# A state-space mixer on one core: the row sums of squares moved from POOL to ACT, PE and DVE, and the split weights stored in the first batch and read back in the second

## The chip, the cores and the metric

One NeuronCore of a Trainium2 chip. The time is device time in microseconds of one launch. The engines are PE (TensorE), ACT (ScalarE), DVE (VectorE), POOL (GpSimd) and SP (SyncE), which issues every DMA of this kernel; 16 DMA engines move the bytes.

## What is computed

Two macaron layers over 2 batches of 512 tokens of 256 channels. Only the last layer's mixer is touched by the change; the reference of it, cut:

```python
zxbcdt = hidden_states @ W_in
z = zxbcdt[..., :D_INNER]                       # D_INNER = 64 heads * 64 = 4096
xbc = _causal_conv1d(zxbcdt[..., D_INNER:...], conv_w, conv_b)   # 4 taps, then silu
x, Bm, Cm = ...
dt = softplus(dt + dt_bias)
y = _ssd(x, dt, A, Bm, Cm, CHUNK) + D * x       # chunks of 128 tokens
yg = y * silu(z)
rms = rsqrt(mean(yg * yg, axis=-1) + EPS)       # over the 4096 channels
return (yg * rms * norm_w) @ W_out
```

## The kernel before, in words

Six stages run one after the other, with a barrier between them: feed-forward (0, 2, 3, 5), attention (1) and the mixer (4). The mixer takes channels in tiles of 128 (CT = 32 tiles a batch), with the channels on the partitions and the 512 tokens of a batch along the free dimension. Two tiles are a pair, and a **turn** handles the front part of one pair (A and B: projections, convolution, weights of the scan) and the back part of the pair before (a_ and b_: scan products, gate, output product). There are 16 turns a batch (0 to 15, 16 to 31) and a last half turn; turns(...) gives them to every engine in the same order, most of them in a hardware loop, turns 0, 15, 16, 17, 31 and the half turn written out. All order between engines is by semaphores; a semaphore "m_..." counts tiles.

One turn on each engine, by the names of the helpers:

- PE: project_x(A), the six products w * x of split weights and split activations (L1182); differences(A, 0) (L1201, L1202); inter(a_) (L1218); differences(A, 1); intra(a_) (L1228); project_x(B); differences(B, 0); project_z(A); differences(B, 1); inter(b_), intra(b_); product(a_) (L1237); turn_x(A) (L1209, transposes); project_z(B); turn_x(B); product(b_).
- ACT: last_tap(A) (L1312), exponentials (L1318), decays(a_) (L1323), decays(b_), last_tap(B), exponentials, scale_out (L1330), keep_high(A + 2) (L1304: the high part WH of the next pair's weights), a table load, silu_x (L1337) and silu_z (L1342) of A and B with keep_turned (L1348) between, keep_high(B + 2), a table load.
- DVE: tap 1 to 3 of A (L1466), decay(a_) (L1495), skip(a_) (L1502), weights (L1474), both (L1508), gate (L1516, which writes YG), the taps of B, the back part of b_, weigh (L1485).
- POOL: add_squares(a_): YQ = YG * YG (L1427) and YA += YQ (L1429); keep_low(A + 2) (L1409: the low part WL = weights - WH); add_squares(b_); keep_low(B + 2).
- SP: the weights of the tile two further on into WZX (L945), one load for A and one for B; the decay rows CSE, one load per tile (L988), which repeats 2 rows of DRAM over 64 partitions each and waits for decays to have read the buffer; the differences (L950, L951); the output weights (L993).

WH and WL have two slots, one for A and one for B: `WH, WL = [v[:, :, 0:DK * 2 * P]... for v in (HH, HL)]`. The weights of all 32 tiles are loaded and split in both batches. At the end of a batch (close), PE sums YA over its 128 partitions with a column of ones (L1286), DVE and POOL make the factor of each token from it, and DVE adds the scaled output into X. The sizes that matter here:

```python
YQ = ma.take(SEQ)
YA = ma.take(2, SEQ)
WZX = ma.take(2, DK, 2 * P)     # 2 slots of 256 KB
CSE = ma.take(2, SEQ)
```

Of the kernel before, what the change touches and what calls it, by code (L numbers as in the profile page):

```python
# [90 lines left out]
def macaron(nc, a, stages=6):  # L91
    ctx = ExitStack()
    with ctx:
# [38 lines left out]

        csm = nc.dram_tensor("cs_split", [BATCH, 2, CT, 2, SEQ], fp32, kind="Internal").ap()
# [101 lines left out]
        YQ = ma.take(SEQ)  # L235
        YA = ma.take(2, SEQ)
# [621 lines left out]
        def att_sync(sp):  # L858
# [21 lines left out]
            "scalar": ["m_cv", "m_xs", "m_sz", "m_e", "m_wos", "m_wh", "m_xk"],  # L880
            "vector": ["m_c1", "m_c2", "m_conv", "m_t1", "m_t2", "m_t3", "m_yg", "m_xw"],
            "pool": ["m_sq", "m_ya", "m_wl"],
# [35 lines left out]
        def turns(eng, step, close):  # L918

            step(Turn(eng, 0), 0, None)  # L920
            with eng.Fori(0, PAIR - 2) as k:
                step(Turn(eng, k + 1), 0, 0)
# [12 lines left out]
        def mix_sync(sp):  # L935
# [38 lines left out]
            def step(t, front, back, more=True, opening=False):  # L974
# [4 lines left out]
                def next_zx(par):  # L979
                    sp.wait_ge(sem("m_wl"), t.at(par))  # L980
                    if isinstance(t.g, int):
                        load_zx(par, (2 * t.g + 2 + par) % UNITS)
                    else:
                        load_zx(par, t.tile(b, 2 + par))
# [11 lines left out]
                if more:  # L996
                    next_zx(0)
                load_cse(0)
                load_cse(1)
                if more:  # L1000
                    next_zx(1)
                    sp.wait_ge(sem("m_d"), t.head(B, 1))
                    if isinstance(t.g, int):
                        after = t.g + 1
                        load_differences(after // PAIR, 2 * (after % PAIR))
                    else:
                        load_differences(b, t.tile(b, 2))
                load_wo(0)
                load_wo(1)

# [160 lines left out]
        def mix_tensor(pe):  # L1171
# [3 lines left out]
            def step(t, front, back, more=True, opening=False):  # L1175
# [11 lines left out]
                def project_x(u):  # L1187
                    pe.wait_ge(sem("m_wl"), t.at(u))
                    pe.wait_ge(sem("m_conv"), t.at(u - 1))
                    project(u % 2, BX, P).then_inc(sem("m_x"), 1)  # L1190
# [21 lines left out]
                def inter(u):  # L1212
                    pe.wait_ge(sem("m_xw"), t.at(u))
                    pe.wait_ge(sem("m_t1"), t.at(u - 1))
                    for dst in (1, 2, 3):
# [25 lines left out]

                def clear():
# [11 lines left out]
                if opening:  # L1254
                    close(0)
                    pe.wait_ge(sem("mix_ms"), 1)
# [21 lines left out]
                if bk:  # L1278
                    product(b_)

            def close(b):

                pe.wait_ge(sem("m_ya"), (b + 1) * UNITS + CREDIT)
                pe.wait_ge(sem("m_t2"), (b + 1) * UNITS + CREDIT)
                for c in range(CHUNKS):
                    mm = pe.matmul(ps[:, BPY, c:c + 1], YA[:, b, c * P:(c + 1) * P], ones[:, 0:1], start=True, stop=True)  # L1286
                mm.then_inc(sem("mix_ss"), 1)

            turns(pe, step, close)

        def mix_scalar(act):
# [7 lines left out]
            def step(t, front, back, more=True, opening=False):  # L1299
                def keep_high(u):  # L1300

                    act.wait_ge(sem(f"zx_loaded{u % 2}"), t.loads(u // 2))
                    act.wait_ge(sem("m_z"), t.at(u - 2))
                    act.activation(WH[:, u % 2, :, :], WZX[:, u % 2, :, :], ACT.Copy).then_inc(sem("m_wh"), 1)  # L1304
# [44 lines left out]

                fr, bk = front is not None, back is not None  # L1350
# [13 lines left out]
                if bk:  # L1364
                    scale_out(a_)
                    scale_out(b_)
                if not fr:
                    return
                if more:
                    keep_high(A + 2)  # L1370
# [7 lines left out]
                if more:  # L1378
                    keep_high(B + 2)
                act.activation(warm[:, 1:2], ones[:, 0:1], ACT.Exp)  # L1380
# [3 lines left out]
        def mix_pool(pool):  # L1384
# [38 lines left out]
            def step(t, front, back, more=True, opening=False):  # L1423
                def add_squares(u):
                    pool.wait_ge(sem("m_yg"), t.at(u))
                    pool.wait_ge(sem("m_ya"), t.at(u - 1))
                    pool.tensor_tensor(YQ, YG[:, u % 2, :], YG[:, u % 2, :], ALU.mult).then_inc(sem("m_sq"), 1)  # L1427
                    pool.wait_ge(sem("m_sq"), t.at(u))
                    pool.tensor_tensor(YA[:, back, :], YA[:, back, :], YQ, ALU.add).then_inc(sem("m_ya"), 1)  # L1429

                if opening:
                    close(0)
                if back is not None:
                    add_squares(a_)
                if more:
                    keep_low(t, A + 2)
                if back is not None:
                    add_squares(b_)
                if more:
# [4 lines left out]
        def mix_vector(dve):  # L1444
            dve.wait_ge(sem("prep_done"), 2)

            def close(b):

                dve.wait_ge(sem("mix_ss"), b + 1)
                dve.tensor_scalar(ssq[:, 0:CHUNKS], ps[:, BPY, 0:CHUNKS], 1.0 / INNER, LN_EPS, ALU.mult,  # L1450
# [10 lines left out]
            def step(t, front, back, more=True, opening=False):  # L1461
# [29 lines left out]
                def decay(u):  # L1491

                    dve.wait_ge(sem("m_pi"), t.at(u))
                    dve.wait_ge(sem("m_e"), t.at(u))
# [290 lines left out]
```

## Time and profile before

| | |
|---|---|
| three runs | 1135.85, 1136.58 (median), 1138.73 us |
| the profiled execution | 1135.94 us, of which the span of its instructions is 1133.9 us |
| the mixer's turns within the span | from about 447 to 1062 us |
| busy share of the span | PE 74%, DVE 82%, ACT 52%, POOL 42% |
| DMA | 56.32 MB, mean 50 GB/s |

### The profile page before, as it was taken

The page shows a single profiled execution, that of the slowest core. Times are in us where ns is not written, and L with a number is a line of the kernel's source. Part 1 is how long each engine was busy: PE and PEld are TensorE (multiplying, and loading weights), DVE is VectorE, ACT ScalarE, POOL GpSimd, SP SyncE. Part 2 cuts the span into 40 slices and gives each one's busy share as a digit, 9 for nine tenths or more (in the row PEclk, how much of TensorE's full clock was granted, in tenths as well). Part 3 has the DMA queues.
Part 4 walks back from the last instruction along what each step waited for, and adds up shares of the span by engine and source line. Part 5 has one row for each costly group of instructions (what it writes and reads, how often), then busy time and mean ns, then how long its engine had stood idle before and what let it go on. Part 6 is the DMA issues. An engine that isn't in the chain of part 4 may idle for free. (4 is left out here: it accounts for less than half of the span.)

```text
span 1133.9 us, 17595 instructions
## 1 busy us (share of the span) xinstructions
PE 840.8 (74%) x4916; PEld 663.0 (58%) x4952; DVE 926.9 (82%) x1324; ACT 585.6 (52%) x960; POOL 476.7 (42%) x384
## 2 busy tenths in 40 slices
PE   4743312316859673899999999998999999999695
PEld 3632211215658543677777777777777777777585
DVE  5978998917975555799999999998999999999654
ACT  3522211103436254667676767676767676767173
POOL 2424366342436521234343434353434343434364
PEclk9966555558969876999999999999999999999898
DMA  5010001011000102212121212121212121311001
GB/s 181 1 47 0 10 0 28 9 28 56 0 1 1 37 1 73 78 55 89 54 89 54 88 58 84 56 88 54 89 55 87 60 82 54 88 54 61 1 1 37
DMA packets 53724, 56.32 MB, mean 50 GB/s; under 512 B 20480, under 2 KB 35584, under 8 KB 53568
## 3 DMA queue, kind: packets, MB, share of 16 engines
q1 hardware_dynamic: 53696, 55.98, 16.2%
q8 instruction: 14, 0.23, 0.1%
q14 instruction: 14, 0.11, 0.0%
HBM read 52.56 MB, written 3.41 MB: 49 GB/s over the span
## 5 line engine op out<-in xcount | busy, mean ns | idle before, releaser
L1427 POOL TENSOR_TENSOR arena<-arena 128x512 f32<-128x512 f32 x64 | 77.5, 1211 | 334.5 <-DVE arena L1516 334.5
L1466 DVE SCALAR_TENSOR_TENSOR arena<-ps,arena 128x511 f32<-128x511 f32 (+2 forms) x192 | 143.2, 746 | 48.3 <-ACT arena L1312 37.1
L1485 DVE TENSOR_TENSOR arena<-arena 128x384 f32<-128x384 f32 (+2 forms) x192 | 155.1, 873 | 3.9 <-ACT arena L1348 3.1
L1182 PE MATMUL ps<-XH,HH 128*128 128x512 f32 x256 | 112.8, 440 | 23.4 <-DVE arena L1466 19.8
L1474 DVE TENSOR_TENSOR arena<-arena 128x512 f32<-128x512 f32 x128 | 126.0, 985 | 0.5 <-PE ps L1228 0.5
L1237 PE MATMUL ps<-arena 128*128 128x256 f32 x512 | 124.4, 385 | 1.3 <-DVE arena L1516 1.3
L1409 POOL TENSOR_TENSOR HL<-arena,HH 128x512 fp32r<-128x512 f32 x64 | 85.5, 1337 | 54.5 <-ACT HH L1295 39.8
L419 PE MATMUL ps<-XH,ring 128*128 128x512 f32 x224 | 90.1, 402 | 17.2 <-DVE arena L513 14.4
L1312 ACT ACTIVATE arena<-ps,arena 128x512 f32<-128x512 f32 x64 | 49.9, 779 | 101.5 <-PE ps L1182 99.4
L1237 PEld LDWEIGHTS ps<-arena 128*128 128x128 f32 x512 | 91.7, 189 | 17.6 <-issue 5.3
L1182 PE MATMUL ps<-XL,HH 128*128 128x512 f32 x256 | 101.3, 396 | 0.0
L1182 PE MATMUL ps<-XH,HL 128*128 128x512 f32 x256 | 100.9, 394 | 0.0
L1218 PEld LDWEIGHTS ps<-arena 128*128 128x128 f32 x768 | 95.5, 191 | 5.4 <-DVE arena L1485 1.0
L1218 PE MATMUL ps<-arena 128*128 128x128 f32 x768 | 96.1, 275 | 0.6 <-DVE arena L1485 0.6
L1429 POOL TENSOR_TENSOR arena<-arena 128x512 f32<-128x512 f32 x64 | 93.9, 1467 | 5.0
L1318 ACT ACTIVATE arena<-ps 128x512 f32<-128x512 f32 x128 | 76.0, 594 | 35.7 <-PE ps L1202 35.6
L419 PE MATMUL ps<-XL,ring 128*128 128x512 f32 x224 | 88.6, 395 | 0.0
L1202 PE MATMUL ps<-DM,ring 128*128 128x512 f32 x128 | 74.8, 584 | 0.3 <-ACT arena L1318 0.3
L1182 PEld LDWEIGHTS ps<-XH,HH 128*128 128x128 f32 x256 | 48.5, 189 | 39.5 <-issue 30.5
L1228 PE MATMUL ps<-arena 128*64 128x128 f32 x1024 | 70.6, 279 | 0.9 <-DVE ssq L1450 0.9
L352 POOL CAST ring<-W 128x512 fp32r (+5 forms) x56 | 33.9, 625 | 77.2 <-PE ps L431 52.2
L431 PE MATMUL ps<-ring,HH 128*128 128x256 f32 x224 | 58.3, 295 | 9.5 <-DVE HL L520 9.5
(212 smaller groups left out, 1972.9 us busy)
## 6 DMA issues: line engine op xcount, KB each, us to landing
arena<-in_w_zx SPq DMA_DIRECT2D x64, 256.0 KB, 5.8
arena<-cs_rows SPq DMA_DIRECT2D x64, 256.0 KB
arena<-in_w_out SPq DMA_DIRECT2D x64, 128.0 KB, 7.3
W<-in_w SPq DMA_DIRECT2D x1, 2304.0 KB, 10.4
arena<-in_w_gu SPq DMA_DIRECT2D x1, 1536.0 KB, 15.7
X<-in_x SPq DMA_DIRECT2D x1, 1024.0 KB, 5.9
attention_rows<-arena SPq DMA_DIRECT2D x8, 128.0 KB, 3.4
arena<-attention_rows SPq DMA_DIRECT2D x2, 512.0 KB, 3.8
```

The lines of the kernel that those rows point to most:

```text
L419: mm = pe.matmul(ps[:, 4 + 2 * n + g, :], ring[:, par, (2 * g + k) * P:(2 * g + k + 1) * P], part[:, k, n * HALF:(n + 1) * HALF], start=(k ...
L1182: mm = pe.matmul(ps[:, bank, :], w[:, par, k, col:col + P], x[:, k, front * SEQ:(front + 1) * SEQ], start=(n == 1), stop=(n == 3 * DK))
L1202: pe.matmul(ps[:, BD_, :], DS[:, u, h, :], DM[:, u, h, :], start=False, stop=True).then_inc(sem("m_d"), 1)
L1218: mm = pe.matmul(ps[:, BPI, (dst - 1) * P:dst * P], XW[:, u % 2, n, :], GO[:, back, n, :], start=(n == parts[0]), stop=(n == parts[-1]))
L1237: mm = pe.matmul(ps[:, BO0 + c // 2, (c % 2) * DIM:(c % 2 + 1) * DIM], YG[:, u % 2, c * P:(c + 1) * P], WOS[:, u % 2, :], start=False, sto ...
L1318: act.activation(EX[:, u, h, :], ps[:, BD_, :], ACT.Exp).then_inc(sem("m_ex"), 1)
L1409: pool.tensor_tensor(WL[:, u % 2, :, :], WZX[:, u % 2, :, :], WH[:, u % 2, :, :].bitcast(fp32), ALU.subtract).then_inc(sem("m_wl"), 1)
L1427: pool.tensor_tensor(YQ, YG[:, u % 2, :], YG[:, u % 2, :], ALU.mult).then_inc(sem("m_sq"), 1)
L1429: pool.tensor_tensor(YA[:, back, :], YA[:, back, :], YQ, ALU.add).then_inc(sem("m_ya"), 1)
L1466: dve.scalar_tensor_tensor(CV[:, u, s:SEQ], ps[:, BX, 0:SEQ - s], CVP[:, ds(t.tile(front, u), 1), TAPS - 1 - s:TAPS - s].squeeze(1), CV[:, ...
L1474: dve.tensor_tensor(MM[:, u, h, :], EX[:, u, h, :], GM[:, front * CHUNKS:(front + 1) * CHUNKS, :].rearrange("p c i -> p (c i)"), ALU.mult) ...
L1485: ins = dve.tensor_tensor(XW[:, u, lo:lo + n, :].rearrange("p c (h e) -> p c h e", h=2), blocks(XTK[:, u, 0:n * P]), D6[:, front, lo:lo + ...
```

## The change

- Each tile's squares are made by ACT (`squares`, right behind scale_out for a_, at the turn's end for b_) into a YQ of two slots. PE sums them over the 128 channels with a column of ones, in the next turn, within inter(a_): 8 matmuls of one column a turn. DVE adds the 8 columns of the pair into YA, now 2 x 4 columns a batch (in decay(a_)). POOL's add_squares is gone, and so are the sums of close.
- In the first batch SP stores WH and WL of every tile in DRAM (w_split), ahead of the load of the next weights. keep_high has one more wait: the four stores of its own turn, `t.value(64, 64)`, each of which counts 16.
- In the second batch nothing is split: keep_high and keep_low are left out, and SP loads WH and WL from w_split (second_pass), with project_x waiting for them. The first of these loads are in turn 15, after a wait for all stores.
- Turn 1 is written out too.

```diff
--- before
+++ after
+        wsp = nc.dram_tensor("w_split", [2, CT, P, DK, 2 * P], fp32, kind="Internal").ap()
...
-        YQ = ma.take(SEQ)
-        YA = ma.take(2, SEQ)
+        YQ = ma.take(2, SEQ)
+        YA = ma.take(BATCH, 2, CHUNKS)
...
@@ mix_sync, step: SP @@
-                def next_zx(par):
+                ends = isinstance(t.g, int) and t.g == PAIR - 1
+
+                def first_pass(par):
+
                     sp.wait_ge(sem("m_wl"), t.at(par))
-                    if isinstance(t.g, int):
-                        load_zx(par, (2 * t.g + 2 + par) % UNITS)
-                    else:
-                        load_zx(par, t.tile(b, 2 + par))
+                    for part, split in ((WH, 0), (WL, 1)):
+                        sp.dma_start(wsp[split, ds(t.tile(0, par), 1), :, :, :].squeeze(0),
+                                     part[:, par, :, :].bitcast(fp32)).then_inc(sem("w_stored"), 16)
+                    if not ends:
+                        load_zx(par, t.tile(0, 2 + par))
+
+                def second_pass(par):
+
+                    sp.wait_ge(sem("m_z"), t.at(par))
+                    sp.wait_ge(sem("w_stored"), 64 * PAIR)
+                    for part, split in ((WH, 0), (WL, 1)):
+                        sp.dma_start(part[:, par, :, :].bitcast(fp32),
+                                     wsp[split, ds(par if ends else t.tile(1, 2 + par), 1), :, :, :].squeeze(0)
+                                     ).then_inc(sem(f"zx_loaded{par}"), 16)
...
-                if more:
-                    next_zx(0)
+                if b == 0:
+                    first_pass(0)
                 load_cse(0)
                 load_cse(1)
+                if b == 0:
+                    first_pass(1)
                 if more:
-                    next_zx(1)
...
+                again = more and (b == 1 or ends)
+                if again:
+                    second_pass(0)
                 load_wo(0)
                 load_wo(1)
+                if again:
+                    second_pass(1)
...
@@ mix_tensor, step: PE @@
                 def project_x(u):
-                    pe.wait_ge(sem("m_wl"), t.at(u))
+                    if front == 0:
+                        pe.wait_ge(sem("m_wl"), t.at(u))
+                    else:
+                        pe.wait_ge(sem(f"zx_loaded{u}"), t.value(32, 32 - 16 * PAIR))
...
                     pe.wait_ge(sem("m_t1"), t.at(u - 1))
+                    if u == a_ and not (isinstance(t.g, int) and t.g == 1):
+                        sums(a_ - 2)
+                        sums(b_ - 2)
...
+                def sums(u):
+
+                    pe.wait_ge(sem("m_sq"), t.at(u))
+                    for c in range(CHUNKS):
+                        at_ = 3 * P + (u % 2) * CHUNKS + c
+                        mm = pe.matmul(ps[:, BPI, at_:at_ + 1], YQ[:, u % 2, c * P:(c + 1) * P], ones[:, 0:1],
+                                       start=True, stop=True)
+                    return mm
...
-                if opening:
-                    close(0)
-                    pe.wait_ge(sem("mix_ms"), 1)
...
+                if not fr:
+                    pe.wait_ge(sem("m_t1"), t.at(b_))
+                    sums(a_)
+                    sums(b_).then_inc(sem("mix_ss"), 1)
...
@@ mix_scalar, step: ACT @@
                     act.wait_ge(sem("m_z"), t.at(u - 2))
+                    act.wait_ge(sem("w_stored"), t.value(64, 64))
                     act.activation(WH[:, u % 2, :, :], WZX[:, u % 2, :, :], ACT.Copy).then_inc(sem("m_wh"), 1)
...
+
+                def squares(u):
+                    act.wait_ge(sem("m_yg"), t.at(u))
+                    act.wait_ge(sem("m_pi"), t.at(a_))
+                    act.activation(YQ[:, u % 2, :], YG[:, u % 2, :], ACT.Square).then_inc(sem("m_sq"), 1)
...
                     scale_out(b_)
+                    squares(a_)
                 if not fr:
+                    squares(b_)
                     return
-                if more:
+                if more and front == 0 and not (isinstance(t.g, int) and t.g == PAIR - 1):
                     keep_high(A + 2)
...
+                if bk:
+                    squares(b_)
                 act.activation(warm[:, 1:2], ones[:, 0:1], ACT.Exp)
...
@@ mix_pool, step: POOL @@
-                def add_squares(u):
-                    pool.wait_ge(sem("m_yg"), t.at(u))
-                    pool.wait_ge(sem("m_ya"), t.at(u - 1))
-                    pool.tensor_tensor(YQ, YG[:, u % 2, :], YG[:, u % 2, :], ALU.mult).then_inc(sem("m_sq"), 1)
-                    pool.wait_ge(sem("m_sq"), t.at(u))
-                    pool.tensor_tensor(YA[:, back, :], YA[:, back, :], YQ, ALU.add).then_inc(sem("m_ya"), 1)
-
                 if opening:
                     close(0)
-                if back is not None:
-                    add_squares(a_)
-                if more:
+                splits = more and front == 0 and not (isinstance(t.g, int) and t.g == PAIR - 1)
+                if splits:
                     keep_low(t, A + 2)
...
@@ mix_vector: DVE @@
...
+                dve.wait_ge(sem("m_ya"), (b + 1) * PAIR - b)
+                if b:
+                    dve.wait_ge(sem("mix_ss"), 1)
+                    vs.step(dve.tensor_tensor(YA[:, b, :, :], YA[:, b, :, :], ps[:, BPI, 3 * P:3 * P + 2 * CHUNKS]
+                                              .rearrange("p (u c) -> p u c", u=2), ALU.add))
+                vs.wait(dve)
+                vs.step(dve.tensor_tensor(ssq[:, 0:CHUNKS], YA[:, b, 0, :], YA[:, b, 1, :], ALU.add))
+                vs.wait(dve)
...
                     dve.wait_ge(sem("m_pi"), t.at(u))
+                    if u == a_ and not (isinstance(t.g, int) and t.g == 1):
+                        acc = YA[:, 0 if opening else back, :, :]
+                        dve.tensor_tensor(acc, acc, ps[:, BPI, 3 * P:3 * P + 2 * CHUNKS]
+                                                  .rearrange("p (u c) -> p u c", u=2), ALU.add).then_inc(sem("m_ya"), 1)
                     dve.wait_ge(sem("m_e"), t.at(u))
```

How the instructions move, at three places. First SP in the loop of the first batch, before (in_w_zx are the weights, cs_rows the decay rows, HH and HL hold WH and WL):

```order
L945 ISA [waits m_wl]
L945 DMA arena<-in_w_zx 128x512
...
L988 ISA [waits m_e]
L988 DMA arena<-cs_rows 128x1x512
L988 ISA [waits m_e]
L988 DMA arena<-cs_rows 128x1x512
L980 REGISTER_ALU
L945 ISA [waits m_wl]
L945 DMA arena<-in_w_zx 128x512
L1002 REGISTER_ALU
L950 ISA [waits m_d]
```

and now:

```order
L987 ISA [waits m_wl]
L987 DMA w_split<-HH 128x512
...
L1003 ISA [waits m_e]
L1003 DMA arena<-cs_rows 128x1x512
L1003 ISA [waits m_e]
L1003 DMA arena<-cs_rows 128x1x512
L985 REGISTER_ALU
L987 ISA [waits m_wl]
L987 DMA w_split<-HH 128x512
L987 ISA
L987 DMA w_split<-HL 128x512
L947 ISA
L947 DMA arena<-in_w_zx 128x512
```

Behind the two loads of decay rows there was one load of weights; there are now two stores and that load.

ACT in the same loop, from scale_out(b_) on, before:

```order
L1330 ISA [waits wo_loaded1,m_out]
L1330 ACTIVATE arena<-arena 128x256
L1302 REGISTER_ALU
L1304 ACTIVATE HH<-arena 128x512 [waits m_z,zx_loaded0]
L1371 ACT_TABLE_LOAD
L1371 ACTIVATE warm<-ones 128x1
L1337 ACTIVATE arena<-arena 128x512 [waits m_t2,m_conv]
```

and now (L1383 is squares, L1334 keep_high, L1408 the table load for silu):

```order
L1360 ISA [waits wo_loaded1,m_out]
L1360 ACTIVATE arena<-arena 128x256
L1383 ACTIVATE arena<-arena 128x512 [waits m_pi,m_yg]
L1331 REGISTER_ALU
L1333 ISA [waits m_z,zx_loaded0]
L1334 ACTIVATE HH<-arena 128x512 [waits w_stored]
L1408 ACT_TABLE_LOAD
L1408 ACTIVATE warm<-ones 128x1
L1367 ACTIVATE arena<-arena 128x512 [waits m_t2,m_conv]
```

keep_high waits for w_stored too, and the table load and both silus stand behind it.

PE in the same loop, around inter(a_), before:

```order
L1202 MATMUL ps<-DM,ring 128x512
L1213 REGISTER_ALU
L1218 MATMUL ps<-arena 128x128 [waits m_t1,m_xw]
L1218 MATMUL ps<-arena 128x128 x5
L1200 REGISTER_ALU
L1201 MATMUL ps<-negm,identb 128x512 [waits m_ex]
```

and now:

```order
L1226 MATMUL ps<-DM,ring 128x512
L1237 REGISTER_ALU
L1271 REGISTER_ALU [waits m_t1,m_xw]
L1274 MATMUL ps<-ones,arena 128x1 [waits m_sq]
L1274 MATMUL ps<-ones,arena 128x1 x3
L1274 MATMUL ps<-ones,arena 128x1 [waits m_sq]
L1274 MATMUL ps<-ones,arena 128x1 x3
L1245 MATMUL ps<-arena 128x128 x6
L1224 REGISTER_ALU
L1225 MATMUL ps<-negm,identb 128x512 [waits m_ex]
```

Eight matmuls of one column stand ahead of the six of inter(a_), and so ahead of everything behind it in the turn.

## Rows read from the trace of the kernel before

**Rows 1.** Windows of the steady loop (busy us of each engine, clock, DMA share, GB/s).
```profile
500.00:750.00 250.00, 229.64 (x1476) 181.10 (x1489) 232.74 (x320) 172.67 (x294) 107.65 (x81) 1.00 0.22 70
```

**Rows 2.** Timeline of one turn, later part (start us, us, engine, line, what, idle).
```profile
609.19 0.62 ACT L1337 ACTIVATE arena<-arena 128x512 f32<-128x512 f32 x1
...
610.35 0.50 PE L1182 MATMUL ps<-XH,HH 128*128 128x512 f32 x1
...
611.60 0.40 PE L1182 MATMUL ps<-XL,HH 128*128 128x512 f32 x1
...
612.96 0.63 PE L1209 MATMUL ps<-ident,arena 128*128 128x128 f32 x4 [0.96 <-ACT arena L1348]
...
614.97 0.58 PE L1182 MATMUL ps<-XH,HH 128*128 128x512 f32 x1
...
617.99 2.54 DVE L1466 SCALAR_TENSOR_TENSOR arena<-ps,arena 128x511 f32<-128x511 f32 x3
...
618.20 0.63 ACT L1323 ACTIVATE arena<-arena 128x512 f32<-128x512 f32 x1
```

**Rows 3.** Timeline, the next turn: from the second back part to the table load.
```profile
618.92 1.10 PE L1228 MATMUL ps<-arena 128*64 128x128 f32 x16
...
620.67 0.47 PE L1182 MATMUL ps<-XH,HH 128*128 128x512 f32 x1 [0.65 <-DVE arena L1466]
...
623.58 0.75 DVE L1466 SCALAR_TENSOR_TENSOR arena<-ps,arena 128x511 f32<-128x511 f32 x1 [0.87 <-ACT arena L1312]
...
625.99 0.62 ACT L1304 ACTIVATE HH<-arena 128x512 fp32r<-128x512 f32 x1
...
628.03 0.61 ACT L1337 ACTIVATE arena<-arena 128x512 f32<-128x512 f32 x1
```

**Rows 4.** Timeline, DVE's product of weights: alone, and beside POOL.
```profile
621.56 0.69 DVE L1474 TENSOR_TENSOR arena<-arena 128x512 f32<-128x512 f32 x1
...
625.51 1.09 DVE L1474 TENSOR_TENSOR arena<-arena 128x512 f32<-128x512 f32 x1
```

**Rows 5.** Timeline of SP's queue in the same turn (issue start, issue time).
```profile
619.01 1.94 SPq L988 DMA_DIRECT2D arena<-cs_rows  x2
...
621.21 1.41 SPq L945 DMA_DIRECT2D arena<-in_w_zx  x1
```

**Rows 6.** Landing of line 945's load issued at 621.21.
```profile
DMA to landing us min/median/max: 11.4/11.4/11.4
```

**Rows 7.** Windows of half a us (last two columns: DMA share, GB/s).
```profile
622.00:622.50 0.50, 0.50 (x4) 0.36 (x3) 0.50 (x2) 0.00 (x0) 0.00 (x0) 1.00 0.13 49
...
624.50:625.00 0.50, 0.50 (x7) 0.50 (x6) 0.50 (x2) 0.30 (x1) 0.00 (x0) 1.00 0.96 360
...
634.00:634.50 0.50, 0.50 (x4) 0.41 (x3) 0.50 (x1) 0.50 (x1) 0.50 (x1) 1.00 0.00 0
```

**Rows 8.** DMA issues of the page: 128 KB stores on an empty queue (KB each, landing).
```profile
cs_split<-HH SPq DMA_DIRECT2D x2, 128.0 KB, 3.0
```

**Rows 9.** Timeline at the change of batch: four column sums on PE.
```profile
767.70 1.09 PEld L1286 LDWEIGHTS ps<-ones,arena 128*128 128x128 f32 x8
```

**Rows 10.** Windows after PE's pause in turn 0 (clock: third column from the right).
```profile
458.00:460.00 2.00, 0.12 (x1) 0.12 (x2) 2.00 (x3) 1.99 (x4) 1.60 (x1) 1.00 0.51 157
...
461.00:462.00 1.00, 1.00 (x4) 0.81 (x3) 0.65 (x2) 0.32 (x1) 0.00 (x0) 0.50 0.79 241
...
463.00:464.00 1.00, 1.00 (x6) 0.90 (x5) 0.00 (x0) 0.74 (x2) 0.00 (x0) 0.50 0.00 0
```

**Rows 11.** Timeline, turn 0, and project_x(A) of two turns written out.
```profile
447.02 1.28 SPq L988 DMA_DIRECT2D arena<-cs_rows  x2
...
457.17 0.62 ACT L1304 ACTIVATE HH<-arena 128x512 fp32r<-128x512 f32 x1
...
746.17 0.58 PE L1182 MATMUL ps<-XH,HH 128*128 128x512 f32 x1
...
764.13 0.58 PE L1182 MATMUL ps<-XH,HH 128*128 128x512 f32 x1
```

More of the change, by code:

```diff
@@ L879, in macaron @@
             "tensor": ["m_x", "m_z", "m_xt", "m_pi", "m_py", "m_out"],
-            "scalar": ["m_cv", "m_xs", "m_sz", "m_e", "m_wos", "m_wh", "m_xk"],
+            "scalar": ["m_cv", "m_xs", "m_sz", "m_e", "m_wos", "m_wh", "m_xk", "m_sq"],
             "vector": ["m_c1", "m_c2", "m_conv", "m_t1", "m_t2", "m_t3", "m_yg", "m_xw"],
-            "pool": ["m_sq", "m_ya", "m_wl"],
+            "pool": ["m_wl"],
             "sync": [],
@@ L920, in turns @@
             step(Turn(eng, 0), 0, None)
-            with eng.Fori(0, PAIR - 2) as k:
-                step(Turn(eng, k + 1), 0, 0)
+            step(Turn(eng, 1), 0, 0)
+            with eng.Fori(0, PAIR - 3) as k:
+                step(Turn(eng, k + 2), 0, 0)
             step(Turn(eng, PAIR - 1), 0, 0)
@@ L1279, in step @@
                     product(b_)
[L1281 to L1289, printed above, removed]
+                if not fr:
+                    pe.wait_ge(sem("m_t1"), t.at(b_))
+                    sums(a_)
+                    sums(b_).then_inc(sem("mix_ss"), 1)
+            turns(pe, step, lambda b: None)
         def mix_scalar(act):
@@ L1377, in step @@
                 keep_turned(B)
-                if more:
+                if more and front == 0 and not (isinstance(t.g, int) and t.g == PAIR - 1):
                     keep_high(B + 2)
+                if bk:
+                    squares(b_)
                 act.activation(warm[:, 1:2], ones[:, 0:1], ACT.Exp)
@@ L1423, in step @@
             def step(t, front, back, more=True, opening=False):
-                def add_squares(u):
-                    pool.wait_ge(sem("m_yg"), t.at(u))
-                    pool.wait_ge(sem("m_ya"), t.at(u - 1))
-                    pool.tensor_tensor(YQ, YG[:, u % 2, :], YG[:, u % 2, :], ALU.mult).then_inc(sem("m_sq"), 1)
-                    pool.wait_ge(sem("m_sq"), t.at(u))
-                    pool.tensor_tensor(YA[:, back, :], YA[:, back, :], YQ, ALU.add).then_inc(sem("m_ya"), 1)
                 if opening:
                     close(0)
-                if back is not None:
-                    add_squares(a_)
-                if more:
+                splits = more and front == 0 and not (isinstance(t.g, int) and t.g == PAIR - 1)
+                if splits:
                     keep_low(t, A + 2)
-                if back is not None:
-                    add_squares(b_)
-                if more:
+                if splits:
                     keep_low(t, B + 2)
@@ L1445, in mix_vector @@
             dve.wait_ge(sem("prep_done"), 2)
+            dve.wait_ge(sem("ya_zero"), 1)
             def close(b):
-                dve.wait_ge(sem("mix_ss"), b + 1)
-                dve.tensor_scalar(ssq[:, 0:CHUNKS], ps[:, BPY, 0:CHUNKS], 1.0 / INNER, LN_EPS, ALU.mult,
+                dve.wait_ge(sem("m_ya"), (b + 1) * PAIR - b)
[6 more added lines that the diff above has]
+                vs.wait(dve)
+                dve.tensor_scalar(ssq[:, 0:CHUNKS], ssq[:, 0:CHUNKS], 1.0 / INNER, LN_EPS, ALU.mult,
                                   ALU.add).then_inc(sem("mix_ms"), 1)
```

## Prediction

> **What bounds the kernel now.** The profile's engine shares come first: DVE 82%, PE 74%. They are averages over six stages, so I read the mixer's steady loop by itself. In its 250 us [rows 1] DVE is busy 233, PE 230, and POOL 108: no engine is full. The timeline of one turn then shows how they wait for each other. A turn takes 18.84 us: silu_x(A) starts at 609.19 and again at 628.03 [rows 2, 3]. The chain runs through all three engines. turn_x(B) starts at 612.96, when ACT has kept the turned tile; project_x(A) follows at 614.97, ACT's last tap, DVE's three taps of A from 617.99 to 620.53 [rows 2]; project_x(B) starts at 620.67 after PE has idled 0.65 us, and DVE idles 0.87 us before the first tap of B at 623.58 [rows 3]. From there DVE works without a gap until the back part of b_ lets silu_x(B) go, and the circle closes. So a DVE operation between 623.58 and the end of skip(b_) sets the time, and so does a PE delay of more than 0.65 us ahead of project_x(B).
>
> The second thing to read is what nobody waits for now: the DMAs. SP issues two loads of decay rows from 619.01, then the weights' load for B at 621.21 [rows 5], and that load lands 11.4 us later, at 632.6 [rows 6]. The windows tell why: at 622 the DMA share is 0.13, which is 2 engines of 16, at 49 GB/s [rows 7]. A load of decay rows is 256 KB and repeats two rows, and it goes through two engines: 256 KB at 49 GB/s is 5.2 us, two of them 10.5 us. At 624.5 the other 14 engines do their share of the weights at once (0.96), but the two have theirs in the queue behind the decay rows; they are idle again only at 634 [rows 7]. Today the 11.4 us cost nothing, since these weights are wanted at the next turn's end.
>
> **The change, part by part.** POOL loses two operations a tile. DVE's product of weights takes 0.69 us alone and 1.09 beside POOL [rows 4], and three of four in a turn lie beside it: 3 x 0.40 = 1.2 us less on the closed circle, less than that in the first batch, where keep_low stays.
>
> PE gains 8 matmuls of one column, as 16 instructions. Four of them stood at the batch's end as 8 loads in 1.09 us [rows 9]: the eight take 2.1 us. They stand in inter(a_), ahead of differences(A, 1), intra(a_) (618.92 now) and project_x(B) (620.67), where there are 0.65 us of slack [rows 3]. project_x(B) starts 1.4 us later (lower bound 0, were they hidden; upper 2.1). DVE's taps of B are as late. All later steps of ACT and PE shift with it: silu_x(A) from 628.03 to 629.4; from it to project_z(B) 1.16 us (609.19 to 610.35), and 1.48 until PE is free (611.60 and one pitch of 0.23) [rows 2]: turn_x(B) could start at 632.1, where it starts at 631.80 now (612.96 plus a turn). So PE's and ACT's part alone makes a turn of 19.1 us, and the 1.2 us that DVE wins end in a wait.
>
> ACT gains two squares of 128 x 512, priced by keep_high of the same shape, 0.62 us [rows 3]. In the second batch they replace the two keep_high. In the first squares(a_) comes on top, ahead of silu_x(A). DVE's sum of 8 columns comes before the wait of 0.87 us [rows 3] and is hidden, but would cost some 0.15 us a turn without it.
>
> The stores are the large term. In the first batch keep_high(A + 2) waits for all four stores of its own turn. Two of them, for B, are issued behind the decay rows. I count from decays(a_) at 618.20, which releases the first of these loads. The weights' load lands 14.4 us after it (632.6); the two stores that now stand in its place land one transfer later: 256 KB over 16 engines is 16 KB on each, at 25 GB/s (49 over two) 0.65 us. So w_stored is complete 15.1 us after decays(a_), at 633.3, while ACT is at keep_high at 625.99, or 626.6 with squares(a_) before it [rows 2, 3, 6, 7]. ACT stands 6.7 us, and behind it are the table load and both silus. From there: keep_high to silu_x(A) 2.04 us (625.99 to 628.03); to project_z(B) 1.16; to turn_x(B) 1.48; to project_x(A) 2.01; to the next decays(a_) 3.23 (614.97 to 618.20) [rows 2, 3]. With 15.1 that is a new closed circle of **25.0 us**, 6.2 more than 18.84. It holds the sums, squares and DVE's relief within it: they are hidden under the store.
>
> PE stands still too: turn_x(A) moves from about 628.7 to 636. In turn 0 PE was nearly idle from 458 to 460, and the granted clock was 0.50 (1.2 GHz) in the windows from 461 to 464 [rows 10]: some 3.3 us at half speed, of which half, 1.65 us, is lost. I take this for each stalled turn, as PE is the chain right behind the stall; bounds 0 and 2.5. So a stalled turn is 7.8 us longer.
>
> The sum. Turn 0: its decay rows are issued at 447.02, 0.8 later with two more issues ahead (an estimate); 13.6 (619.01 to 632.6) and 0.65 on, the stores land at 462.1, where keep_high stood at 457.17 [rows 11]: +5. Turns 1 to 14: 14 x 7.8 = +110. Turn 15 has no keep_high, but SP waits for the last stores before it issues the first loads of split weights: 15.1, one issue of 0.4 and 3.0 to land, the time of a store on an empty queue [rows 8], are 18.5 us after decays(a_); with 3.23 it is 21.8 where a written-out turn takes 17.96 (746.17 to 764.13) [rows 11]: +4. Second batch: the loads for A stand behind the decay rows as well, 14.4 + 0.65 and some 0.4 for the small loads ahead of them, 15.5 after decays(a_); with 3.23 a turn of 18.8 to 18.9. PE's 19.1 is the longer. 13 loop turns x 0.26 and two written-out ones x 1.1: +6. The ends of both batches (POOL's last squares go, more sums come behind product(b_)): 0, within 1 us. In all +125 on the 1135.9 of the profiled execution, which stands 0.6 below the median of 1136.6: **1261 us**.
>
> **The rivals.** *The stores land in time (9%).* The 128 KB stores of the mixer's start land in 3.0 us [rows 8]; if those of the loop did, issued by about 623.5, they would be there at 626.5 and ACT would hardly wait. Then a turn of the first batch is 19.1 + 0.6 for squares(a_), less at most a little of DVE's relief: 15 x 0.8 = +12, with +6 for the second batch 1154 us. Against it speaks the weights' load of the same form and queue, which took 11.4 us [rows 6]. The Trainium skill, DMA: Bandwidth & Descriptors (Anatomy of one DMA), gives about 2 us fixed and then the bytes over 436 GB/s, which makes an estimate of 2.6 us for 256 KB; by that rule this rival is right. The same page (Why a DMA increments its semaphore by 16 and not by 1) says that a DMA whose slowest dimension is 2 is put on the two lowest-numbered engines, one of 128 rows on all 16, and so on these two also; the share of 0.13 bears it out.
>
> *DVE's relief sets the time (3%; the other side).* If the stores landed in time and the column sums ran in PE's pauses, the circle would be shorter by the 1.2 us between 623.58 and skip(b_) in all 31 turns: 1099 us. It decides where the sums delay project_x(B) by less than the 1.2 us won; for that they would have to take under 1.9 us and the ACT chain to have slack, but it has none beyond 1.1 us (611.83 to 612.96) [rows 2], and rows 9 say 2.1.
>
> *Gains and losses cancel (2%)*: within 0.3%, or 3.4 us, which is about what a measurement of this kernel can tell from no change.
>
> **How the numbers follow.** The stall has 86%. Its own bounds: clock lost 0 to 2.5 us in 14 turns, -23 to +12; the two stores overlapping (no second 0.65), -9, or a store's completion 0.7 longer than a load's, +10; second batch -6 to +15. That is 1223 to 1298, and I give 1218 to 1300. It leaves out the rivals (14%) and few per cent of the stall. Only slower fits both the forecast and the first rival: slower 0.95, same 0.02, faster 0.03.
>
> **What would show it.** ACT's waits name the stores (w_split) before keep_high, about 6.7 us in 15 turns. silu_x(A) comes every 25 to 27 us in the first batch and about every 19.1 in the second. PE pauses before turn_x(A) and its clock falls to 0.50 behind it. The weights products of DVE are at 0.69 us throughout the second batch, with a longer wait before its tap of B. PE's 8 column sums take 2.1 us a turn. The prediction is wrong if the stores land within 5 us of their issue, if turns of the first batch stay under 21 us, or if those of the second are below 18.6.

## The result, and the profile after

The changed kernel takes 1278.38 us (median of 4 runs, 1272.2 to 1280.09), where the kernel before, on the same chips, takes 1137.65 (4 runs, 1135.85 to 1139.49). The ratio is 1.1227, 95% [1.1184, 1.127]: slower. The forecast was 1261 us, with a range of 1218 to 1300.

The page of the kernel after begins with the span and the engines' shares:

```profile
span 1277.5 us, 18616 instructions
PE 939.2 (74%) x5448; PEld 752.8 (59%) x5448; DVE 823.4 (64%) x1358; ACT 604.0 (47%) x992; POOL 262.4 (21%) x224
```

DVE's share fell from 82% to 64%, and POOL's work in the mixer from 108 of 250 us [rows 1] to 19 of 240 in the loop of the first batch and 1 of 323 in the second. Yet the kernel is longer. DVE and POOL have less to do; ACT has about what it had (604 us, before 585.6) and PE is busy for longer (939, before 841, part of it at a lower clock). In the first batch all of them wait more. These are windows of the first batch, the second batch, and one stretch of the first batch's loop (start:end, length, busy us of PE, PEld, DVE, ACT, POOL, then granted clock, DMA share, GB/s):

```profile
446.00:872.00 426.00, 326.75 (x1942) 263.33 (x1941) 227.72 (x388) 218.83 (x374) 33.32 (x32) 0.86 0.26 88
872.00:1195.00 323.00, 315.49 (x2085) 252.61 (x2083) 222.46 (x409) 209.84 (x359) 1.02 (x1) 0.98 0.29 94
500.00:740.00 240.00, 183.37 (x1129) 149.61 (x1128) 128.83 (x219) 122.25 (x210) 18.56 (x17) 0.88 0.27 89
```

PE works 77% of the first batch at a mean clock of 0.86, and 98% of the second at 0.98. The loss is in the first batch. ACT loads the table for the silus once a turn (L1408, before L1371), so the starts of that load mark the turns. Turn 0 ends 4.9 us later than before, turns 1 to 14 take 383.0 us where they took 263.1 (27.4 each for 18.8), turns 15 and 16 take 47.0 for 36.3, and turns 17 to 31 take 292.6 for 283.9. That is +4.9, +119.9, +10.6 and +8.7; the ends give 0.5 back; together 143.6 us, the difference of the two spans (1277.5 and 1133.9).

What the first batch waits for stands in the waits of 500 to 800 us (us in total, times, longest):

```profile
DVE arena L1522 <- ACT arena L1378: 95.0, 22, 6.9
...
PE ps L1233 <- ACT arena L1367: 69.3, 11, 6.8
...
ACT HH L1334 <- DMA w_split<-HL: 64.4, 11, 6.4
```

A row names who waits and for whom. DVE waits for ACT, PE's turn_x (L1233) waits for ACT's silu_x (L1367), and ACT's keep_high (L1334) waits for the store of the low halves. Only the last names something that isn't itself waiting. Over the whole kernel that wait, at its line, is

```profile
  DMA w_split<-HL: 87.8, 15
```

15 times, 5.85 us each. The timeline of one turn shows it from store to store (start, length, engine, line, what, and in brackets the idle time before it and its releaser):

```profile
626.12 0.63 ACT L1334 ACTIVATE HH<-arena 128x512 fp32r<-128x512 f32 x1 [5.72 <-DMA w_split<-HL]
626.76 1.28 ACT L1408 ACT_TABLE_LOAD   x1
...
628.17 0.61 ACT L1367 ACTIVATE arena<-arena 128x512 f32<-128x512 f32 x1
...
628.84 1.11 PE L1233 MATMUL ps<-ident,arena 128*128 128x128 f32 x4 [6.17 <-ACT arena L1367]
...
636.97 1.84 PE L1274 MATMUL ps<-ones,arena 128*128 128x1 f32 x16
...
638.19 0.63 ACT L1353 ACTIVATE arena<-arena 128x512 f32<-128x512 f32 x1
...
639.00 3.67 SPq L1003 DMA_DIRECT2D arena<-cs_rows  x2
...
641.67 0.50 PE L1203 MATMUL ps<-XH,HH 128*128 128x512 f32 x1
...
642.93 0.34 SPq L987 DMA_DIRECT2D w_split<-HH  x1
643.47 0.65 SPq L987 DMA_DIRECT2D w_split<-HL  x1
...
653.69 0.63 ACT L1334 ACTIVATE HH<-arena 128x512 fp32r<-128x512 f32 x1 [6.02 <-DMA w_split<-HL]
```

The table load and silu_x(A) stand behind keep_high on ACT, and turn_x(A) behind them: PE is idle for 6.17 us. decays(a_) at 638.19 lets SP issue the two loads of decay rows, and the stores for B follow behind them. keep_high goes 15.50 us after decays(a_). That is when the store issued at 643.47 has landed (KB, us from issue to landing):

```profile
w_split<-HL SPq DMA_DIRECT2D x1, 256.0 KB, 10.2
```

The pair for A, which is issued ahead of the decay rows, lands in 2.0 and 2.2 us: same shape, same queue, another place in it. After PE's pause the clock is low (windows, columns as above):

```profile
624.00:626.00 2.00, 0.00 (x0) 0.00 (x0) 0.53 (x1) 0.00 (x0) 0.00 (x0) 1.00 0.13 51
626.00:628.00 2.00, 0.00 (x0) 0.00 (x0) 0.00 (x0) 1.86 (x2) 1.09 (x1) 0.70 0.09 33
...
629.00:630.00 1.00, 1.00 (x5) 1.00 (x6) 0.00 (x0) 0.80 (x3) 0.00 (x0) 0.50 1.03 383
...
633.00:634.00 1.00, 1.00 (x5) 0.88 (x4) 0.00 (x0) 0.74 (x3) 0.00 (x0) 0.68 0.00 0
634.00:635.00 1.00, 1.00 (x7) 0.86 (x6) 0.86 (x2) 1.00 (x2) 0.41 (x1) 1.00 0.00 0
```

While ACT waits, the DMA share is 0.13 at 51 GB/s, the two engines of [rows 7]. PE works from 628.84 to about 633.7 at 0.50 (1.2 GHz): 4.9 us, of which half, some 2.4, is lost (an estimate from these windows; a run below tests it).

At the change of batch the first loads of split weights are late, and the clock falls once more (it is 0.50 from 876 to 886 us, windows in the last section), which the prediction had not counted:

```profile
875.30 0.50 PE L1203 MATMUL ps<-XH,HH 128*128 128x512 f32 x1 [2.34 <-DMA HL<-w_split]
...
878.36 3.41 PE L1274 MATMUL ps<-ones,arena 128*128 128x1 f32 x16
...
884.57 0.16 DVE L1533 TENSOR_TENSOR arena<-arena,ps 128x8 f32<-128x8 f32 x1 [3.64 <-PE ps L1245]
```

The same sums that take 1.84 us in the loop take 3.41 here. In the second batch the loop turns take 19.5 us. PE waits for the weights' load there (waits of 900 to 1180 us), and two rows of SP's queue show when it is issued:

```profile
PE ps L1203 <- DMA HL<-w_split: 4.2, 12, 0.7
```

```profile
1009.51 0.36 SPq L997 DMA_DIRECT2D HH<-w_split  x1
1010.06 0.36 SPq L997 DMA_DIRECT2D HL<-w_split  x1
```

The second lands 6.3 us after its issue, 16.1 us after decays(a_) at 1000.23. DVE's product of weights takes 0.684 us throughout (minimum, median, maximum ns), where it took 1.09 beside POOL [rows 4]:

```profile
L1511 DVE TENSOR_TENSOR arena<-arena x128: 679/684/695, 450.9 to 1186.8; 128x512 f32<-128x512 f32 x128
```

### The profile page after: what moved, and what is told of

It reads as the page before. It is cut to its first block and busy times, and to the rows that moved or that the text cites. A ratio compares the mean times of both kernels' runs of the same rounds, so it can differ in the third digit from the quotient of the medians.

```text
span 1277.5 us, 18616 instructions
## 1 busy us (share of the span) xinstructions
PE 939.2 (74%) x5448; PEld 752.8 (59%) x5448; DVE 823.4 (64%) x1358; ACT 604.0 (47%) x992; POOL 262.4 (21%) x224
## 5 line engine op out<-in xcount | busy, mean ns | idle before, releaser
L1522 DVE TENSOR_TENSOR arena<-arena 128x384 f32<-128x384 f32 (+2 forms) x192 | 84.1, 493 | 138.1 <-ACT arena L1378 137.7
L1203 PE MATMUL ps<-XH,HH 128*128 128x512 f32 x256 | 121.2, 473 | 11.4 <-DMA HL<-w_split 6.5
L1233 PE MATMUL ps<-ident,arena 128*128 128x128 f32 x256 | 53.8, 348 | 97.9 <-ACT arena L1367 96.9
L1448 POOL TENSOR_TENSOR HL<-arena,HH 128x512 fp32r<-128x512 f32 x32 | 35.3, 1104 | 415.1 <-ACT HH L1334 375.3
L1203 PE MATMUL ps<-XL,HH 128*128 128x512 f32 x256 | 109.3, 427 | 0.0
L1203 PE MATMUL ps<-XH,HL 128*128 128x512 f32 x256 | 109.2, 426 | 0.0
L1233 PEld LDWEIGHTS ps<-ident,arena 128*128 128x128 f32 x256 | 38.3, 179 | 118.0 <-ACT arena L1367 107.2
L420 PE MATMUL ps<-XH,ring 128*128 128x512 f32 x224 | 92.0, 411 | 16.1 <-DVE arena L514 13.2
L1511 DVE TENSOR_TENSOR arena<-arena 128x512 f32<-128x512 f32 x128 | 87.6, 685 | 6.2 <-PE ps L1255 4.4
L1203 PEld LDWEIGHTS ps<-XH,HH 128*128 128x128 f32 x256 | 53.2, 208 | 32.2 <-issue 19.9
L1543 DVE SCALAR_TENSOR_TENSOR arena<-arena,ps 128x512 f32<-128x512 f32 x64 | 47.7, 745 | 28.0 <-PE ps L1255 27.7
```

The source lines that it names most:

```text
L420: mm = pe.matmul(ps[:, 4 + 2 * n + g, :], ring[:, par, (2 * g + k) * P:(2 * g + k + 1) * P], part[:, k, n * HALF:(n + 1) * HALF], start=(k ...
L1203: mm = pe.matmul(ps[:, bank, :], w[:, par, k, col:col + P], x[:, k, front * SEQ:(front + 1) * SEQ], start=(n == 1), stop=(n == 3 * DK))
L1233: mm = pe.transpose(ps[:, BXT, c * P:(c + 1) * P], XS[:, u % 2, c * P:(c + 1) * P], ident[:, :])
L1511: dve.tensor_tensor(MM[:, u, h, :], EX[:, u, h, :], GM[:, front * CHUNKS:(front + 1) * CHUNKS, :].rearrange("p c i -> p (c i)"), ALU.mult) ...
L1522: ins = dve.tensor_tensor(XW[:, u, lo:lo + n, :].rearrange("p c (h e) -> p c h e", h=2), blocks(XTK[:, u, 0:n * P]), D6[:, front, lo:lo + ...
```

## The experiments

The theory: SP's queue puts the stores for B behind two loads that use 2 of 16 DMA engines, ACT waits for them, and PE's clock falls in the pause. The rivals: any wait for a store costs this much, the stores are slow themselves, or the squares and sums are what costs. The numbers with each are the median, the range of the runs, and the ratio to the kernel before with its 95% interval. All variants are edits of the changed kernel unless said otherwise.

**Each tile's keep_high waits for its own stores.** The stores for B count on a second semaphore (one used up earlier, which stands at 128).

```diff
-  part[:, par, :, :].bitcast(fp32)).then_inc(sem("w_stored"), 16)
+  part[:, par, :, :].bitcast(fp32)).then_inc(sem(("w_stored", "ao_stored")[par]), 16)
...
-  act.wait_ge(sem("w_stored"), t.value(64, 64))
+  act.wait_ge(sem(("w_stored", "ao_stored")[u % 2]), t.value(32, 32 + 128 * (u % 2)))
```

> The changed kernel, but keep_high of a slot waits only for the two stores of its own slot (a semaphore for each slot); for A these are issued at the turn's start, ahead of the decay rows. Theory (the stores of B wait behind the decay rows in two DMA engines, and ACT waits for them at keep_high(A + 2)): ACT's wait before keep_high(A + 2), 5.9 us a turn in the changed kernel, is gone; a turn of the first batch falls from 27.4 us to 19.1 to 20.0, and the kernel to 1150 to 1170 us. Rival (the stores are slow in themselves, by their number or as writes): the wait stays, above 3 us a turn, and the kernel stays over 1230 us.

1161.63 us (1160.44 to 1163.16), 1.0223 [1.0199, 1.0247]. 117 of the 141 us are gone, though the stores of B's low halves still land 9.6 to 11.4 us after their issue. So what the change waits for is not the writing of the tile that keep_high is about to overwrite. The rest shows a smaller wait in the same place; this is the waits' view of 500 to 740 us:

```profile
ACT HH L1334 <- DMA arena<-in_w_zx: 20.4, 12, 2.2
```

The load of the weights that keep_high splits stands behind the stores, and it is late too: first-batch turns are 19.8 us in the median (19.3 to 21.5).

**Both tiles' stores ahead of the decay rows.** Nothing but the order on SP's queue is changed.

```diff
                 if b == 0:
                     first_pass(0)
+                    first_pass(1)
                 load_cse(0)
                 load_cse(1)
-                if b == 0:
-                    first_pass(1)
```

> The changed kernel, but SP issues the stores of B (and the weights' load behind them) ahead of the two loads of decay rows; all waits as they are, keep_high(A + 2) still waits for all four stores. Theory (place in the queue behind the decay rows): the stores of B land in 2 to 4 us instead of 10.2, ACT does not wait, turns of 19.1 to 20.0 us, 1150 to 1170 us. Rival (four stores of 256 KB a turn are too much by themselves): the stores still land over 6 us after their issue and the kernel stays over 1230 us.

1149.92 us (1149.43 to 1153.19), 1.0116 [1.0095, 1.0137]. The DMA issues of 500 to 740 us (KB each, median landing):

```profile
w_split<-HH SPq DMA_DIRECT2D x25, 256.0 KB, 2.0
w_split<-HL SPq DMA_DIRECT2D x25, 256.0 KB, 2.3
```

ACT waits for all four stores as in the changed kernel, and no longer stands still, since they land in 2.3 us. Turns of the first batch are 19.34 us. The second batch, whose loads still stand behind the decay rows, stays at 19.2 to 19.8.

**The decay rows over 16 engines.** The order is that of the change; each load is two, each of one row repeated over 64 partitions.

```diff
-  sp.dma_start(CSE[:, par, :], csd[ds(t.value(4, 2 * par - 2 * b * UNITS), 2), b * SEQ:(b + 1) * SEQ]
-               .unsqueeze(1).broadcast_to([2, SP, SEQ])).then_inc(sem(f"cse_loaded{par}"), 16)
+  for h in range(2):
+      sp.dma_start(CSE[h * SP:(h + 1) * SP, par, :],
+                   csd[ds(t.value(4, 2 * par - 2 * b * UNITS + h), 1), b * SEQ:(b + 1) * SEQ]
+                   .broadcast_to([SP, SEQ])).then_inc(sem(f"cse_loaded{par}"), 16)
```

> The changed kernel, but each load of decay rows is issued as two loads of 64 partitions, one for each row, whose slowest dimension is 64 and no longer 2; bytes, order and waits as they are. Theory (a load of two rows runs on 2 of the 16 engines, and all that stands behind it waits): the DMA share of 0.13 over some 10 us is gone, stores of B land in 2 to 5 us, turns of the first batch take 19.1 to 20.0 us and those of the second at most 19.5, 1145 to 1165 us. Rival (the decay rows are slow since they read the same DRAM rows 64 times): share and landing stay, over 1230 us.

1145.85 us (1144.22 to 1150.3), 1.0094 [1.006, 1.0129]. The same bytes, in the same place of the queue, land in 2.8 us, and the stores behind them are no longer held up (DMA issues, 500 to 740 us):

```profile
arena<-cs_rows SPq DMA_DIRECT2D x50, 128.0 KB, 2.8
...
w_split<-HL SPq DMA_DIRECT2D x24, 256.0 KB, 2.6
```

Turns are 19.34 us in the first batch and 18.90 in the second. A window of the second says what bounds it then:

```profile
800.00:1040.00 240.00, 240.00 (x1593) 194.81 (x1617) 174.46 (x319) 164.90 (x282) 0.00 (x0) 1.00 0.32 100
```

PE is busy 240.00 of 240 us. Here DVE's relief is worth nothing. The ends of matmuls are modelled in the profile, so this figure alone doesn't prove that PE is full; the two runs with bf16 sums below test it.

**The same edit in the kernel before.** A control: what does it give where nobody waits behind the decay rows?

> The kernel before with each load of decay rows issued as two loads of 64 partitions. Theory (before the change nobody waits for what stands behind the decay rows): the weights' load of B lands in 3 to 5 us instead of 11.4, and the time stays within 0.3% of 1137.7. Rival (the queue cost the kernel before too): faster by 0.5% or more.

1137.32 us (1134.96 to 1138.51, 12 runs), 0.9995 [0.9985, 1.0006]. The edit does its work on the queue: the weights' load for B, 11.4 us before [rows 6], lands in 3.0. The time doesn't change. The slow loads were free until something that is waited for was put behind them.

**PE kept busy in its pause.** 24 bf16 matmuls of zeros, 512 columns each, ahead of turn_x(A) in turns 0 to 14, into a bank that turn_x(A) overwrites.

```diff
+  if more and front == 0 and not (isinstance(t.g, int) and t.g == PAIR - 1):
+      pe.wait_ge(sem("m_xk"), t.at(A - 1))
+      for _ in range(24):
+          pe.matmul(ps[:, BXT, :], zerob[:, 0:P], zerob[:, :], start=True, stop=True)
```

> The changed kernel with 24 more bf16 matmuls of zeros (512 columns) on PE in turns 0 to 14, in its pause before turn_x(A), into the bank that turn_x(A) overwrites. They change no result. Theory (part of a stalled turn is that PE runs at 1.2 GHz behind its pause, from 626.6 to 633.7 us in the profile, of which 4.9 us are in use: 2.4 us lost a turn): the clock stays at 1.0 in these turns, a turn falls from 27.4 to 25.0 us and the kernel by 30 to 36 us, to 1242 to 1250. Rival (the clock costs only what the prediction took, 1.65 us, or less since other waits fill in): 1254 to 1278 us.

1247.14 us (1243.4 to 1253.57), 1.0986 [1.0935, 1.1038]. The window of the loop:

```profile
500.00:740.00 240.00, 229.51 (x1414) 168.13 (x1441) 140.34 (x239) 130.16 (x226) 21.05 (x19) 1.00 0.28 96
```

The clock is 1.00 throughout, the stall is still there (ACT waits 5.7 us), and a turn takes 25.1 us instead of 27.4. So of the 8.6 us by which a stalled turn is longer, 6.3 are the closed circle (the chain of waits that runs from the store back to itself) and 2.3 the clock.

**The halves by themselves.** Only the squares and sums (the weights split in both batches, as before):

> Only the first half of the change: squares on ACT, sums by PE and DVE; the weights are loaded and split in both batches as before, nothing is stored. Theory (PE's sums in front of project_x(B) cost more than DVE wins, and squares(a_) stands ahead of silu_x(A) where keep_high is kept): turns of 19.34 us in both batches, as in the first batch of the kernel with the stores ahead, so 1148 to 1155 us against 1137.7. Rival (the squares gain, and only the stores cost): at most 1137 us.

1152.15 us (1151.69 to 1153.08), 1.0133 [1.0114, 1.0153]; turns of 19.34 us in both batches. Only the stores and loads of split weights (POOL squares as before):

> Only the second half of the change: the split weights are stored in the first batch and loaded back in the second; squares and their sums stay on POOL and at the batch's end, as before. Theory (the whole stall comes from the stores behind the decay rows): ACT waits 6 to 7 us before keep_high(A + 2), turns of 26.5 to 28 us in the first batch, 18.6 to 19.5 in the second, 1255 to 1280 us. Rival (the sums on PE are needed for the stall to hurt): under 1230 us.

1271.49 us (1267.45 to 1273.22), 1.1178 [1.1151, 1.1205]; turns of 27.2 us in the first batch and 19.4 in the second. Its waits, of 500 to 740 us and of 900 to 1140:

```profile
ACT HH L1328 <- DMA w_split<-HL: 66.8, 9, 7.7
```

```profile
PE ps L1202 <- DMA HL<-w_split: 9.1, 11, 1.6
```

The store half alone makes all of the first batch's stall. It makes the second batch's 19.4 as well: without column sums PE has more room and waits longer for the load, 0.83 us each.

**The store half, with the decay rows over 16 engines** (both edits have been shown above):

> Only the second half of the change (stores, loads back), with each load of decay rows as two loads of 64 partitions; squares and sums on POOL and at the batch's end, as before. Theory (the queue is all that was wrong with keeping the split weights): no wait of ACT before keep_high, turns of 18.8 in the first batch; in the second POOL no longer splits, and DVE's products of weights lie beside POOL less: 17.9 to 18.5, so 1125 to 1135 us. Rival (keeping them is worth nothing, since POOL's squares still slow DVE): within 0.3% of 1138.

1126.72 us (1125.75 to 1127.31), 0.9899 [0.9883, 0.9914]; turns of 18.86 and 18.40 us. Freed from the queue, keeping the split weights gains 0.5 us in each turn of the second batch, and the kernel is 11.5 us faster than before.

**The squares half, with squares and ones in bf16.** This and the next one round the squares to bf16 before they are summed; nothing else is computed differently.

```diff
-  YQ = ma.take(2, SEQ)
+  YQ = ma.take(2, SEQ // 2).bitcast(bf16)
...
-  ... YQ[:, u % 2, c * P:(c + 1) * P], ones[:, 0:1],
+  ... YQ[:, u % 2, c * P:(c + 1) * P], onesb[:, 0:1],
```

> Only the first half of the change with bf16 squares and a bf16 column of ones; weights loaded and split in both batches, nothing stored, decay rows as before. Theory (the two-pass sums are what made the squares a loss): turns of 18.3 us in both batches, as in the first batch of the kernel with both mends (18.27), so 1117 to 1124 us. Rival (the gain of that kernel comes from the kept weights): 1135 us or more.

1120.7 us (1120.44 to 1125.12), 0.9865 [0.9844, 0.9885]. The half that cost 14 us in fp32 gains 17.6 in bf16. ACT's squares take 0.62 us whether they write fp32 or bf16, so it is the sums on PE that make the difference.

**All of it: the change, the decay rows over 16 engines, squares in bf16.**

> The changed kernel with the decay rows over 16 engines, and in addition the squares kept in bf16 and summed with a bf16 column of ones, 8 matmuls of one pass in place of 8 of two. Theory (with the queue mended PE sets the turn: it is busy all of 240 us in the second batch, and the sums are 1.84 us of its 18.90): the sums take 0.4 to 0.9 us, turns of the second batch 17.6 to 18.1, of the first 18.2 to 18.9 (19.34 now), 1105 to 1128 us, faster than both kernels. Rival (DVE's and ACT's part of the circle sets the turn, and PE only looks full since matmul ends are modelled): over 1137 us, with turns above 18.6 in the second batch.

1109.79 us (1107.06 to 1111.85, 5 runs), 0.9759 [0.974, 0.9778]: faster than both kernels. The sums in its second batch, then those of the fp32 variant with rows over 16 engines, then this variant's window of 800 to 1040 us:

```profile
902.62 0.35 PE L1277 MATMUL ps<-onesb,arena 128*128 128x1 bf16 x8
```

```profile
907.13 1.84 PE L1276 MATMUL ps<-ones,arena 128*128 128x1 f32 x16
```

```profile
800.00:1040.00 240.00, 230.89 (x1601) 181.38 (x1599) 182.94 (x341) 167.53 (x287) 1.01 (x1) 1.00 0.31 96
```

The 1.5 us that the sums give back leave PE 9 us of slack in 240, and the turn falls from 18.90 to 17.82 us. Now DVE's relief is felt: against the kernel before, ACT makes two squares in place of two splits in this batch and PE has the sums on top, so of the three engines on the circle only DVE has less to do.

## Why the prediction was right or wrong

**The stall: right, by its mechanism.** The order on the queue, the engines that the decay rows use, and the wait each got a run that changes one thing: own stores, stores first, 16 engines. Of the 12.3% they leave 2.2, 1.2 and 0.9%, and the control without stores shows no difference. The store half alone brings the stall, so the squares and sums aren't its cause. The Trainium skill, DMA: Bandwidth & Descriptors (Why a DMA increments its semaphore by 16 and not by 1), puts a load whose slowest dimension is 2 on two engines; the DMA share of 0.13 agrees. The same page's Anatomy of one DMA gives an estimate of 2.6 us for 256 KB, from a fit to transfers that GpSimd issues, where SP issues these: the stores agree where the queue is free (2.0 to 2.6 us), and the one behind the decay rows took 10.2. The rival that stood beside this rule, 1154 us, is close to what the kernel takes with the stores first (1149.92).

**The stalled turn: 26.65 us predicted, 27.4 measured.** From decays(a_) to keep_high 15.50 for 15.1. The closed circle of 25.0 us was right in size: with PE kept busy it is 25.1. The step that was mis-sized is the clock, taken as 1.65 us a turn from the windows of turn 0 [rows 10], where the low stretch is 3.3 us long; here it is 4.9 us, and a turn lost 2.3 to 2.4. Turns 1 to 14 came to +119.9 for +110; turn 0 to +4.9 for +5. ACT's wait is 5.85 us for 6.7, though the store lands later: ACT reaches keep_high 9.5 us after decays(a_), where I had it there after 8.4. The clock isn't the reason, since with PE kept busy the wait is 5.7 (85.2 us in 15 turns). With the store half alone, without sums and squares, it is 7.4: I had put squares(a_) into ACT's arrival, but not the delay of project_x(B) behind the sums. It starts 3.5 us after decays(a_) here (641.67), where it started 2.5 after it before (620.67 and 618.20). It changes nothing in the turn, as the store ends it.

**The change of batch: +10.6 us, where +4 was predicted; a term was missing.** The store's way was right (22.45 us from decays(a_) to decays(a_), for 21.8). But the pause of PE ahead of it costs clock as well, and that was charged only to the turns with a keep_high. The sums take 3.41 us, and DVE waits 3.64 us for PE one step on. From decays(a_) at 879.09 to the next one it takes 22.9 us, where the kernel before takes 18.0. With the decay rows over 16 engines the granted clock stays at 1.00 at this place, and the same step takes 19.0. With own stores the clock is 1.00 there too while the loads are still late, and turns 15 and 16 take 40.5 us: 4.2 more than before, about the +4 of the sum. So most of the other 6.4 is the clock, though no run changes it alone.

**The second batch: right in sign, wrong in what bounds it.** I put PE at 19.1 us above the loads at 18.8 to 18.9. It is the other way round: with the queue mended PE is full at 18.90, and with the queue as it is the loads make it 19.5, because they land 16.1 us after decays(a_), not 15.5. The store half alone, with PE's sums taken away, keeps 19.4: that excludes PE. So +8.7 us for +6. PE's part came out smaller because 8 sums take 1.84 us and not the 2.1 taken from [rows 9].

**DVE's relief.** It was said to end in a wait, and it did: the products take 0.684 us, not 1.09, and no turn became shorter. But the condition that I gave for the third rival, sums under 1.9 us, was not enough: at 1.84 PE was still full. At 0.35, with the decay rows mended as well, the relief came through, with 1.08 us a turn of the second batch for the 1.2 worked out. The time of that variant, 1109.79, lies 11 us above that rival's 1099; its first batch, where keep_low stays, gains 0.6 us a turn only.

**squares(a_) in the first batch.** It was priced at 0.62 us on ACT's path. The first batch's turns are 0.44 us longer than the second's with the squares on ACT (19.34 and 18.90), but 0.46 with the squares on POOL (18.86 and 18.40). So the difference between the batches belongs to the splitting that the first batch keeps, and the squares half costs the same 0.5 us in either. In the first batch too the sums are the larger part: with squares(a_) where it is and only the sums and their operands in bf16, the turn falls from 19.34 to 18.27 us, below the 18.86 with the squares on POOL. What squares(a_) costs there by itself stays open: a variant with it behind both silus wasn't tried.

**The sum.** +143.6 us instead of +125: 10 in turns 1 to 14, 6.6 at the change of batch, 2.7 in the second batch. More than half of the miss is PE's clock: 0.7 us in each of 14 turns is 10, and most of the 6.6 comes on top. The total stayed within the range because the terms that it missed were small beside the stall, not because each was right.

## What to carry to other kernels

Before a transfer is put on a queue and waited for, read how many engines the transfers ahead of it use and when the last piece behind them lands: two loads that cost nothing before can hold up everything that is issued after them. A wait on a count that covers more transfers than the buffer about to be overwritten is worth splitting, and a pause of the matrix engine should be priced with the slow clock behind it, wherever a pause arises. When an engine is relieved, ask what the replacement costs on the one that takes over: eight one-column sums in fp32 left PE no pause, and in bf16 left it room (at the price of squares rounded to bf16).

## What the runs showed of the hardware that was not expected

- Where PE paused for 6.17 us, the granted clock was already down (0.70) in the window of 626 to 628 us, before PE began again at 628.84, and it was back at 1.00 in the window from 634. A pause of 2.34 us at the change of batch was followed by a low clock too, from 876 to 886 us:

```profile
876.00:878.00 2.00, 2.00 (x7) 1.19 (x6) 0.00 (x0) 0.20 (x1) 0.00 (x0) 0.50 0.83 281
...
884.00:886.00 2.00, 2.00 (x11) 1.29 (x12) 0.63 (x2) 0.57 (x2) 0.00 (x0) 0.50 0.13 49
```

- Matmuls of zeros in PE's pause bring back 31 us of 1278 (2.3 a turn).
- One-column sums of a 128 x 128 fp32 block run as two instructions each: 16 in 1.84 us, 0.23 us a sum; in bf16 8 in 0.35 us, 0.04 us a sum. That is a factor of 5, where the count of instructions explains 2; what makes the rest no run here shows.
- SP's issue of the two loads of decay rows took 3.67 us in the turn shown above, where it took 1.94 before [rows 5].
